# Two stages of a decoder layer in one block, padded bias rows, and another order of rounding

**Profiler page.** How to read it: one execution, slowest core, us unless ns; L and a number is a source line. 1 busy time by engine, 2 the same in 40 slices (tenths; PEclk the granted TensorE clock), 3 DMA queues, 4 the chain that set the end, 5 groups by cost and what they waited for, 6 DMA issues and landing times. The chain is left out here.

```text
span 2596.2 us, 55340 instructions
## 1 busy us (share of the span) xinstructions
PE 2380.0 (92%) x19873; PEld 1648.9 (64%) x19896; DVE 2057.7 (79%) x4621; ACT 1422.1 (55%) x3875; POOL 882.2 (34%) x1391
## 2 busy tenths in 40 slices
PE   3499999999999999999999999999999999777998
PEld 3266666767676767676767676767676767653443
DVE  6578888888888888888888888888888888456776
ACT  2255565655555556666666666665555554324554
POOL 0223333333333333333333333333323333014554
PEclk9789999999999999999999999999999999788999
DMA  2211121212221111222222222221111010030000
GB/s 90 63 38 49 49 50 49 51 49 51 49 51 49 51 36 51 54 52 55 52 59 57 59 57 59 57 59 35 35 33 35 21 35 20 6 127 5 19 19 25
DMA packets 289341, 120.75 MB, mean 47 GB/s; under 512 B 211462, under 2 KB 267046, under 8 KB 288556
## 3 DMA queue, kind: packets, MB, share of 16 engines
q1 hardware_dynamic: 289068, 117.21, 17.4%
HBM read 85.42 MB, written 31.74 MB: 45 GB/s over the span
## 5 line engine op out<-in xcount | busy, mean ns | idle before, releaser
L1160 DVE SCALAR_TENSOR_TENSOR d_y<-bank,d_cw,d_y 128x508 f32<-128x508 f32 (+2 forms) x576 | 422.4, 733 | 19.2 <-DMA d_XTb<-shape_constants 7.4
L642 POOL TENSOR_TENSOR d_V<-d_tok,d_kinv 128x640 f32<-128x640 f32 (+1 forms) x128 | 123.7, 987 | 446.9 <-issue 428.7
L650 POOL TENSOR_SCALAR d_ms<-d_sso 128x4 f32<-128x4 f32 x64 | 14.5, 227 | 681.9 <-ACT d_junk L1091 681.9
L953 ACT ACTIVATE d_y<-bank,d_cw 128x512 f32<-128x512 f32 x192 | 131.5, 685 | 148.7 <-PE bank L694 148.7
L1336 DVE SCALAR_TENSOR_TENSOR x<-bank,x 128x512 f32<-128x512 f32 x256 | 171.9, 671 | 22.3 <-PE bank L854 22.3
L1181 DVE SCALAR_TENSOR_TENSOR d_yv<-d_th,d_y 128x512 f32<-128x512 f32 x128 | 88.9, 695 | 110.1 <-ACT d_th L963 110.1
L1181 DVE SCALAR_TENSOR_TENSOR d_qT<-d_th,d_y 128x512 f32<-128x512 f32 x64 | 44.3, 691 | 156.7 <-ACT d_th L963 156.7
L1076 ACT ACTIVATE d_thg<-bank 128x384 f32<-128x384 f32 x128 | 62.2, 486 | 185.4 <-PE bank L811 185.4
L666 POOL TENSOR_SCALAR d_K<-d_tok,d_Em 128x96 f32<-128x96 f32 x256 | 145.5, 584 | 0.1
L823 PE MATMUL bank<-d_V,d_XT 128*128 128x192 f32 x512 | 110.7, 339 | 35.4 <-DVE x L1336 35.4
L1002 ACT ACTIVATE d_tok<-bank 128x384 f32<-128x384 f32 x256 | 125.5, 490 | 31.3 <-PE bank L714 27.2
(11 more groups left out here) (288 smaller groups left out, 7063.6 us busy)
## 6 DMA issues: line engine op xcount, KB each, us to landing
lt_blocks<-d_LT SPq DMA_DIRECT2D x64, 256.0 KB, 2.5
d_fw<-turned_gate_w SPq DMA_DIRECT2D x32, 256.0 KB, 3.2
d_XT<-x_blocks SPq DMA_DIRECT2D x128, 64.0 KB, 2.4
d_X<-x_blocks SPq DMA_DIRECT2D x128, 64.0 KB, 2.5
d_fw<-turned_val_w SPq DMA_DIRECT2D x32, 256.0 KB, 3.2
d_fw<-turned_out_w SPq DMA_DIRECT2D x32, 256.0 KB, 2.9
d_st<-in_L_attn_Wg_dram SPq DMA_DIRECT2D x16, 384.0 KB, 4.5
ternary<-d_ft SPq DMA_DIRECT2D x48, 128.0 KB, 2.2
```

What stands on the lines that cost most here:

```text
L642: last = nc.gpsimd.tensor_tensor(V[q][:, :, lo:hi], tok[q][:, :, at:at + hi - lo], over(kinv[:, :], 2, hi - lo), ALU.mult)
L953: nc.scalar.activation(y[(st.p + j) % 2][:, :, :].rearrange("p b t -> p (b t)"), bank[(st.p + j) % 2][:, :], ACT.Copy, scale=cw[:, ds(st.k ...
L1160: nc.vector.scalar_tensor_tensor(out=yy[:, :, tap:], in0=pp[:, :, 0:P - tap], scalar=cw[:, ds(st.kp, 1), t, 3 - tap], in1=yy[:, :, tap:], ...
```

**Old kernel.**

| | before |
|---|---|
| time, median of 3 (lowest, highest) | 2597.93 us (2590.6, 2602.45) |
| the profiled execution's own time | 2598.32 us |
| its span, mean granted TensorE clock | 2596.2 us, 0.97 |
| PE busy over the span | 2380.0 us (92%) |
| DVE, ACT, POOL busy | 2057.7 (79%), 1422.1 (55%), 882.2 (34%) us |
| sets stage begins | 2289.1 us |
| the last statistics of the sets stage / the first operation of the next block | 2343.67 / 2344.32 us |
| first turn of tile u-1's activations in two tiles that follow each other | 2460.96 and 2475.52 us |

**Task.**

```python
x = x + attn(layernorm(x), ...)                  # gated delta rule, 16 heads
x = x + xattn(layernorm(x), ctx_2048, ...)       # each token: the best 2 of its candidate sets
x = x + ffn(layernorm(x), ...)

def xattn(token_states, set_states, desc_router, W_q, b_q, token_to_sets):
    q = token_states @ W_q.T + b_q
    scores = (q @ desc_router.T) / sqrt(512)      # 64 sets, masked by token_to_sets
    keep only the top 2; weights = softmax(scores)
    return weights @ set_states                   # [64, 512] for each batch

def bit_linear(x, w, b):
    gamma_x = clip(max(|x|, last axis), 1e-5)
    x_dq = clip(round(x * 127 / gamma_x), -128, 127) * gamma_x / 127
    gamma_w = clip(mean(|w|), 1e-5)
    w_dq = clip(round(w / gamma_w), -1, 1) * gamma_w
    return x_dq @ w_dq.T + b

def ffn(x):                                       # 512 -> 2048 -> 512
    gate = silu(bit_linear(x, gate_w, gate_b))
    val = bit_linear(x, val_w, val_b)
    return bit_linear(gate * val, out_w, out_b)
```

**Patch.** Both stages become one block, `stage_sets_and_ffn`. The feed-forward stage takes its tiles in group order: its tile t is tile `row[t]` of x, so that its first four tiles are group 0 of the sets stage. The second layer norm's inverse deviation is computed by group (`spread`); tile 0 is normalised between `finish(2)` and `finish(3)`, and rounded inside `finish(3)`. ScalarE runs one Silu on a single column at the end of its sets work. `grow`, `s6` and `s6T` grow from 6 to 128 rows or columns, with zeros. In VectorE's tile loop the first half of the activations is rounded ahead of value block 2 and the second behind it, where both were behind it. `output` waits for each half of the turned activations by itself. The semaphores of the feed-forward part are now in a dictionary `ffn`, and its functions else are as before.

```diff
-def stage_sets(nc, io, keep):
+def stage_sets_and_ffn(nc, io, keep):
...
+        s6 = fb("s6", [P, P], BF16)
+        s6T = [fb(f"s6T{p}", [P, P], BF16) for p in range(2)]
...
+        row = [i * CH + c for c in range(CH) for i in range(B)]
...
         def _(pool):
-            nc.gpsimd.memset(half[:, :], -0.5).then_inc(s["half_ready"], 1)
+            nc.gpsimd.memset(half[:, :], -0.5).then_inc(s["made"], 1)
+            nc.gpsimd.memset(grow[:, :], 0.0).then_inc(s["made"], 1)
+            nc.gpsimd.memset(s6[:, :], 0.0).then_inc(s["made"], 1)
+            nc.gpsimd.tensor_copy(idb[:, :], ident).then_inc(s["made"], 1)
...
+            def spread(c):
+                pool.wait_ge(s["aggr"], B * c + B)
+                nc.gpsimd.tensor_scalar(fvar[:, c, :], ffn_mv[:, :, :].rearrange("p (b c) m -> p c b m", c=CH)[:, c, :, 1], LN_EPS, None,
+                                        ALU.add).then_inc(s["var_ready"], 1)
+                pool.wait_ge(s["var_ready"], CH + c + 1)
+                nc.gpsimd.tensor_tensor(frstd[:, c, :], fvar[:, c, :], half[:, :], ALU.pow).then_inc(ffn["frstd_ready"], 1)
+
+            sum_weights(0)
+            sum_weights(1)
+            spread(0)
+            sum_weights(2)
+            spread(1)
+            sum_weights(3)
+            spread(2)
...
+            split(0)
+            spread(3)
+            pool.wait_ge(keep["ffn_in"], 128)
...
         def _(pe):
...
-                nc.tensor.transpose(turned[0:6, D:D + P], s6[:, :], idb[:, :]).then_inc(s["hT_done"], 1)
+                nc.tensor.transpose(turned[:, D:D + P], s6[:, :], idb[:, :]).then_inc(ffn["hT_done"], 1)
...
             def hidden(t, f):
...
+                if t == 0 and f < 2:
+                    pe.wait_ge(s["added"], B * (CH - 1) + f + 1)
...
             def output(t):
-                pe.wait_ge(s["aqT_ready"], 2 * t + 2)
-                past(pe, s["out_ready"], t)
+                past(pe, ffn["out_ready"], t)
                 for k in range(NH):
+                    if k % 8 == 0:
+                        pe.wait_ge(ffn["aqT_ready"], 2 * t + k // 8 + 1)
...
         def _(a):
...
+            nc.scalar.activation(warm[:, :], half[:, 0:1], ACT.Silu)
...
         def _(v):
...
+                stat(2)
+                if between:
+                    between()
+                stat(3)
...
-            select(3)
-            finish(2)
-            finish(3)
...
+            select(3)
+            finish(2)
             norm(0)
-            quantize(0)
+            finish(3, lambda: quantize(0))
             norm(1)
...
                 if now:
                     value(u, 1)
+                if last:
+                    quantize_a(u - 1, 0)
+                if now:
                     value(u, 2)
                 if last:
-                    quantize_a(u - 1, 0)
                     quantize_a(u - 1, 1)
                 if now:
                     value(u, 3)
```

More of the change, by code:

```diff
@@ L1382, in _ @@
             all_steps(step)
-def stage_sets(nc, io, keep):
+def stage_sets_and_ffn(nc, io, keep):
     x_sb, cst, bank, ffn_mv, M, cb, smv, gam = (keep[k] for k in ("x", "cst", "bank", "ffn_mv", "M", "cb", "smv", "gam"))
+    wgT, wvT, woT, grow, vb, ob = (keep[k] for k in ("wgT", "wvT", "woT", "grow", "vb", "ob"))
+    NH, FB, HF = FF // P, FF // 512, FF // 2
     with ExitStack() as ctx:
@@ L1419, in stage_sets @@
         rows = nc.dram_tensor("gate_rows", (3, FF), BF16).ap()
-        names = """half_ready var_ready rstd_ready ctx_in xT_done xT_ready sc_done scored top_ready topi_ready gap_ready idx_ready eg_ready
-            den_ready w0_ready hit_ready wt_ready wT_done wT_ready o_done added stat aggr gb_in part_done rows_out""".split()
+        names = """made var_ready rstd_ready ctx_in xT_done xT_ready sc_done scored top_ready topi_ready gap_ready idx_ready eg_ready
+            w0_ready hit_ready wt_ready wT_done wT_ready o_done added stat aggr gb_in part_done rows_out""".split()
         s = {name: sem(name) for name in names}
+        warm = fb("warm", [P, 1])
+        fvar = fb("var", [P, CH, B])
+        frstd = fb("rstd", [P, CH, B])
+        idb = fb("idb", [P, P], BF16)
+        hn = fb("hn", [P, D])
+        hr = fb("hr", [P, D])
+        hq = fb("hq", [P, D], BF16)
+        hqT = [fb(f"hqT{p}", [P, KC, P], BF16) for p in range(2)]
+        g4 = [fb(f"g4{p}", [P, 4]) for p in range(2)]
+        s6 = fb("s6", [P, P], BF16)
+        s2 = fb("s2", [P, 2])
+        s6T = [fb(f"s6T{p}", [P, P], BF16) for p in range(2)]
+        fs = [fb(f"fs{p}", [P, 2]) for p in range(3)]
+        zg = [fb(f"zg{p}", [P, FF]) for p in range(2)]
+        zv = [fb(f"zv{p}", [P, FF]) for p in range(2)]
+        aq = fb("aq", [P, FF], BF16)
+        aqT = fb("aqT", [P, NH, P], BF16)
+        am = fb("am", [P, 2])
+        a4 = fb("a4", [P, 4])
+        fo = [fb(f"fo{p}", [P, 1]) for p in range(2)]
+        outt = [fb(f"outt{p}", [P, D]) for p in range(2)]
+        f_names = """frstd_ready norm_link hn_ready hr_ready hq_ready fs_ready split_link hT_done hT_ready gate_done val_done silu_ready zv_ready
+            prod_ready act_link scale_ready fo_ready round_ready aq_ready aqT_done aqT_ready xo_ready out_done out_ready""".split()
+        ffn = {name: fsem(name) for name in f_names}
+        stored = [fsem(f"stored{p}") for p in range(2)]
         block = ctx.enter_context(nc.Block())
@@ L1425, in stage_sets, with past @@
         iota = cst[:, C_IOTA:C_IOTA + NSET]
+        row = [i * CH + c for c in range(CH) for i in range(B)]
+        def past(eng, sem, value):
+            if value > 0:
+                eng.wait_ge(sem, value)
         @block.sync
@@ L1439, in _ @@
             sp.wait_ge(s["rows_out"], 16)
+            sp.wait_ge(s["made"], 2)
             for lo, n in ((0, 3), (3, 2), (5, 1)):
                 sp.dma_start(keep["grow"][lo:lo + n, :], rows[0:n, :]).then_inc(keep["ffn_in"], 16)
+            for t in range(NT):
+                sp.wait_ge(ffn["out_ready"], t + 1)
+                sp.dma_start(io["out"].rearrange("b t d -> (b t) d")[row[t] * P:(row[t] + 1) * P], outt[t % 2][:, :]).then_inc(stored[t % 2], 16)
+            for p in range(2):
+                sp.wait_ge(stored[p], 16 * (NT // 2))
         @block.gpsimd
         def _(pool):
-            nc.gpsimd.memset(half[:, :], -0.5).then_inc(s["half_ready"], 1)
+            nc.gpsimd.memset(half[:, :], -0.5).then_inc(s["made"], 1)
+            nc.gpsimd.memset(grow[:, :], 0.0).then_inc(s["made"], 1)
+            nc.gpsimd.memset(s6[:, :], 0.0).then_inc(s["made"], 1)
+            nc.gpsimd.tensor_copy(idb[:, :], ident).then_inc(s["made"], 1)
             for c in range(CH):
@@ L1452, in _, with sum_weights @@
                 nc.gpsimd.tensor_tensor(rstd[:, c, :], var[:, c, :], half[:, :], ALU.pow).then_inc(s["rstd_ready"], 1)
-            for c in range(CH):
+            def sum_weights(c):
                 pool.wait_ge(s["eg_ready"], c + 1)
@@ new lines, in _, with split @@
+            sum_weights(0)
[5 more added lines that the diff above has]
+            spread(2)
+            def split(t):
+                scale = g4[t % 2][:, 2:3]
+                pool.wait_ge(ffn["hn_ready"], t + 1)
+                past(pool, ffn["hT_done"], t)
+                if t == 0:
+                    pool.wait_ge(s["made"], 3)
+                nc.gpsimd.tensor_copy(s6[:, 0:3], scale.broadcast_to([P, 3])).then_inc(ffn["split_link"], 1)
+                pool.wait_ge(ffn["split_link"], 4 * t + 1)
+                nc.gpsimd.tensor_tensor(s2[:, :], scale.broadcast_to([P, 2]), s6[:, 0:2], ALU.subtract).then_inc(ffn["split_link"], 1)
+                pool.wait_ge(ffn["split_link"], 4 * t + 2)
+                nc.gpsimd.tensor_copy(s6[:, 3:5], s2[:, :]).then_inc(ffn["split_link"], 1)
+                pool.wait_ge(ffn["split_link"], 4 * t + 3)
+                nc.gpsimd.tensor_tensor(s6[:, 5:6], s2[:, 0:1], s6[:, 3:4], ALU.subtract).then_inc(ffn["split_link"], 1)
@@ new lines, in product, with residual @@
+            def product(t, f):
+                fsl = slice(f * 512, (f + 1) * 512)
+                pool.wait_ge(ffn["zv_ready"], t * FB + f + 1)
+                pool.wait_ge(ffn["silu_ready"], t * FB + f + 1)
+                nc.gpsimd.tensor_tensor(zv[t % 2][:, fsl], zv[t % 2][:, fsl], zg[t % 2][:, fsl], ALU.mult).then_inc(ffn["prod_ready"], 1)
+            def residual(t):
+                past(pool, stored[t % 2], 16 * (t // 2))
+                nc.gpsimd.tensor_tensor(outt[t % 2][:, :], x_sb[:, row[t], :], ob[:, :], ALU.add).then_inc(ffn["xo_ready"], 1)
@@ L1460, in _ @@
+            split(0)
+            spread(3)
+            pool.wait_ge(keep["ffn_in"], 128)
+            for t in range(NT):
+                if t + 1 < NT:
+                    split(t + 1)
+                for f in range(FB):
+                    product(t, f)
+                residual(t)
         @block.tensor
@@ L1506, in _, with turn_h @@
                 outputs(c)
+            pe.wait_ge(s["made"], 4)
```

(179 more changed lines are left out.)

192 lines of the change are left out of this document (56 added, 136 removed).

**Outcome.** New time over old: 0.9843, so faster.

| | before | after |
|---|---|---|
| median (lowest, highest) | 2596.55 us (2590.6, 2602.45) | 2554.02 us (2551.06, 2564.38) |
| ratio, 95% interval | | 0.9843, 0.9806 to 0.988 |
| the profiled execution's own time, its span | 2598.32, 2596.2 us | 2551.06, 2549.2 us |

The kernel became 42.5 us faster (1.6%), 8 us under the predicted 2562 and inside the range of 2553 to 2575 us, 1 us from its lower end. From the page of the changed kernel: the span, the busy times, and the granted clock in 40 slices.

What follows compares the result with a forecast made beforehand. The prediction took the feed-forward stage as bound by TensorE's own sequence with one wait per tile, plus a standstill at the seam; 13 + 16 - 2 + 7.5 + 1.5 = 36 us gave 2562 us, range 2553 to 2575.

Steps and rivals of the forecast that it cites:

- Padding the bias matmul from 6 to 128 rows: Feed-forward gate blocks: 128 rows follow their neighbours without the 0.10 us gaps on either side; 64 times 0.2 us, 13 us.
- Rounding the first half of the activations ahead of value block 2: Feed-forward tile loop: rounding it first fills VectorE's idle time and removes TensorE's wait; 15 tiles times 1.08 us, 16 us.
- collisions of VectorE and GpSimd: Feed-forward stage: 2 us subtracted from the gain for VectorE and GpSimd getting in each other's way.
- TensorE was to remain the bound: Feed-forward tile: TensorE needs about 12.6 us, VectorE's serial chain about 12 us, so TensorE stays the bound with little room.
- The seam: Between last set output and first gate matmul: with tile 0 normalised early, that matmul starts at about 2345.5, 7.5 us gained.
- The first matmuls were to come back to full pace: Start of the feed-forward stage: matmuls at half pace may return to pace sooner, 1 to 2 us, 1.5 in the sum.
- The feared lower clock: Feed-forward stage: hardly idle TensorE gets a tenth less pace; with collisions back to 2598 us; chance within 0.5% 0.05, slower 0.02.

**Why the prediction was right, and which terms of its sum were off.**

The direction and the range were right; the sum of 36 us was 6.5 short of the measured 42.5 (2596.55 to 2554.02 us), which lies 1 us from the end of the range. The main cause: TensorE's tile period in the feed-forward stage fell from 14.57 to 12.38 us, because its sequence of operations got 1.03 us shorter (0.84 by the padding of the bias matmuls, 0.19 by the same padding in the turn of their scales) and its one wait of 1.14 us in a tile went away, since VectorE rounds earlier. That is 30.7 of the 40.8 us that the traces show from the last set output on. A further 7.9 us are the seam, from the last set output to the first gate matmul. Against these 40.8 us the sum was 4.8 short; the other 1.7 us belong to the scatter between executions, as the attention stage alone ended up to 14 us apart between kernels. (A turn is a transpose on TensorE; blocks of 512 columns are counted from 0.)

- **Padding the bias matmul from 6 to 128 rows was put at 13 us, from gaps of 0.10 us on both sides.** Right. In the changed kernel with that matmul back on 6 rows, and nothing else changed, a tile takes 13.21 us, and the kernel 2571.6 us; from the last set output on it loses 12.8 us. The gaps are the same with 64 rows. With 6 or 64 rows the weights start loading only with the matmul itself, and so do those of the matmul behind it; with 128 rows they load 0.21 us ahead. In the attention stage of the same kernel 96 rows behind 128 cost nothing (0.86 us after the first of four full matmuls, weights 0.22 us ahead), while weights of 64 columns cost the 0.10 us again (0.95 us). So a different row count alone does not cost. The Trainium skill, page TensorEngine Tiling (Array Packing), section Key Properties, says that a change of the tiling mode drains TensorE, and by its list of modes 64 rows are one of their own. The trace agrees, with 0.10 us on each side; whether a drain or the late load is the first cause no run here separates.
- **Rounding the first half of the activations ahead of value block 2 was put at 16 us.** The mechanism was right, the size was too small. The term took, for 15 tiles, the 1.08 us that TensorE stood idle before it turned the activations. What counts is how much later it starts than its own sequence would let it. Before, that sequence adds up to 13.42 us (four gate and value blocks of 2.15, output 3.45, two turns of activations of 0.45, turn of the next tile's input 0.47) of a period of 14.56, so 1.14 us a tile. In the company of the padding it is more: with the old order alone put back, a tile takes 13.74 us where the sequence is 12.39 (four blocks of 1.94, 3.45, 0.90, 0.28), because the time from value block 2 to the turn does not shrink with TensorE's sequence. That kernel takes 2574.3 us, 20 us more than the changed one, 1.7 of them in late output matmuls at half pace.
- **2 us were held back for collisions of VectorE and GpSimd.** None are on the path: over a tile of 12.39 us TensorE is busy for 12.39 us.
- **TensorE was to remain the bound, at about 12.6 us a tile, with VectorE's circle at about 12.** The order is right, the figures were 0.2 too high. With half of the output product left out, 1.73 us of TensorE's work, the period fell only to 11.85 us, and TensorE waited 1.01 us for the rounding.
- **The turn of the scales was not in the sum.** Its weights have 128 columns where they had 6, and the few columns cost on both sides what the few rows cost. Before, it starts 0.15 us after the last of the four turns ahead of it, and the next matmul 0.15 us after it, where nothing waits (2362.06, 2362.21, 2362.36); in the changed kernel both steps are 0.06 us (2347.47, 2347.53). That is 0.19 us a tile, 3 us in all once the wait behind it is gone; with the old order of rounding it would vanish in the wait. This is read from the two traces; no run took it back alone.
- **The seam was put at 7.5 us.** Measured 7.86 (11.27 to 3.41 us without a gate matmul). With the stages in two blocks, and the padding and the order as in the change, the wait is 11.30 us again and the kernel takes 2564.9 us. The end of a block costs 0.3 us of it; GpSimd's inverse deviations of 16 tiles cost 3.4, since they stood between the last statistics and the first norm. Making only the first norm late, in one block, gives 6.99 us, so 4.3 us come from the single block and 3.6 from the early norm.
- **The first matmuls were to come back to full pace 1 to 2 us sooner.** This step failed. They still start at half pace, with a granted clock of 0.50 (1.2 GHz) in the gap before them, and stay there for 4.99 us, before 5.58. The clock had fallen in the sets stage, at 2316.66 us, after TensorE had been busy for 4.1 of the 6.7 us before, and it rose at 2343.96, with TensorE busy since the first gate matmul. Two kernels that have the same code there (the old order of rounding, half of the output product) had half pace for only 2.84 and 3.27 us, and their way to the first turn is 18.21 and 18.49 us, against 19.34; so about 1 us of this stretch comes and goes with the clock. It gained 1.18 us in the changed kernel. About 0.6 of that go when the bias matmul has 6 rows again (19.95 us), 0.3 are the 0.59 us less at half pace, and the rest was not isolated.
- **The tail was not in the sum.** The last output product now starts after 0.17 us of idle time of TensorE, since it waits for the first half of the turned activations, and not for both (before: 1.34 us). From the last turn to the last eviction it is 4.44 us (2541.47 to 2545.91), before 5.40 us (2587.60 to 2593.00). No run took this back alone; with half of the output product, where it waits for both halves again, TensorE is idle for 1.21 us at that place.
- **The feared lower clock did not come.** The granted clock is 1.00 over a tile in which TensorE never stops.

The three parts taken back one by one (the order of rounding, the 128 rows, the single block) cost 20.0, 12.8 and 9.8 us from the last set output on, 42.6 together against 40.8. In the first and the third about 1.7 us each are late output matmuls at half pace; without them it is 39.3, so the parts add up to within 2 us.

**What to carry to other kernels.**

Where one engine is the bound, write out the starts of its operations over one period and look for two things: distances longer than the operation, and the one wait. Here both were plain in 14.56 us, and together they gave 2.2 us a tile; an operation of another engine that has its input early but stands behind one that has not (rounding behind a value block) can be moved ahead at no cost. A matmul of 6 or 64 rows, or with weights of 6 or 64 columns, inside a stream of full ones is cheaper padded with zeros, if its tiles have the room; 96 rows cost nothing in this trace, so padding all the way may not be needed.

**What the runs showed of the hardware.**

- A matmul with 6 or 64 rows between matmuls of 128 rows costs 0.10 us before and 0.10 us behind it; the one of 128 rows, most of them zeros, costs 0.22 us and nothing more.
- The same 0.10 us on a side appear where the weights have 6 or 64 columns among weights of 128, and do not appear where 96 rows follow 128 (62 places in the attention stage, 0.216 us from start to start). Matmuls with weights of 64 x 64 that follow each other have theirs loaded ahead, and start 0.03 us apart.
- The first 32 turns of the sets stage took 5.35 us in some kernels' traces and 3.68 in others (0.69 and 1.00 granted clock in the first 5.5 us), with and without parts of the change: 3.68 in the changed kernel, with 64 rows and with the late norm, 5.35 in the five others, the kernel before among them. So the 1.63 us of the sets stage in the table of stretches belong to the run, not to the change. The same holds for the last output matmuls.
- GpSimd's power over 128x16 took 2.93 us and over 128x4 1.04 us: a small tile, but at a seam where the other engines wait for it it is on the path.
